# Table requests, two weight splits, one store and the last sums of a decoder layer, rearranged

### What does this kernel compute?

```python
# x: (64, 64, 128); three sublayers, each x = layernorm(x + f(x))
# 1. state-space mixer
u, z = split(x @ W_in.T, 2)
u = silu(conv3(u) + conv_b)
delta = softplus(u @ W_dt.T)
dA = exp(delta @ (-exp(A_proj)).T)
dBu = (delta @ B_proj.T) * u
xs = dA * xs + dBu                  # a scan over the 64 positions
ds = ds + u * xs                    # a second scan, from 1
y = (xs @ C_proj) * z * ds
f1 = y @ W_out.T
# 2. cross-attention on ctx, 16 heads of 64, softmax over 128 keys
# 3. mixture of experts: top 4 of 32 by router, plus a shared expert
h = silu(x @ gate_w[e].T) * (x @ up_w[e].T)
routed = sum(score[k] * (h[e_k] @ down_w[e_k].T) for k in range(4))
f3 = routed + (silu(x @ sgate_w.T) * (x @ sup_w.T)) @ sdown_w.T
```

### Which lines change?

It does five things. ScalarE asks for the table by the function Exp, where it named the set natural_log_exp_and_others, and asks for it once more ahead of dA. The splits of the shared expert's weights move from GpSimd to ScalarE (high parts) and VectorE (low parts), at the end of step 1. At the border between the groups, the first group's last store is issued after the wait for the second group's scatters and after two loads. The sums of tiles 12 to 15 are done one round earlier. In the last part, tiles 28, 29 and 30 are one piece, for the sums and for the stores.

```diff
--- before.py
+++ after.py
@@ -117,8 +117,7 @@
     rest_loads = [(t["cW"][:, :, :], w["C_proj"].rearrange("(c p) d -> p c d", p=P)), (flat(t["woT"]), w["W_out"]), (sg[:, :], w["sgate_w"]), (su[:, :], w["sup_w"]), (t["rT"][:, :], w["router_w"]), (flat(t["sdT"]), w["sdown_w"])]
     splits = [([d[:, :] for d in t["winT"]], win), ([flat(d) for d in t["aT"]], apr), ([flat(d) for d in t["bT"]], bpr),
               ([d[:, :] for d in t["sgT"]], sg), ([d[:, :] for d in t["suT"]], su)]
-    PREPARED = 11
-    SPLIT = 8
+    PREPARED = 13
 
     def four_heads(ap, n):
         half, j = n % 4 // 2, n % 2
@@ -250,7 +249,6 @@
         sp.wait_ge(s_gain, 16 * len(loads))
         sp.wait_ge(s_x1, MTT)
         sp.wait_ge(s_low, PREPARED)
-        sp.wait_ge(s_split, SPLIT)
         for sem, loads_ in ((s_first, first_loads), (s_second, second_loads), (s_heads, head_loads), (s_rest, rest_loads)):
             sp.wait_ge(sem, 16 * len(loads_))
         lead["loads"](sp)
@@ -345,7 +343,6 @@
             early = isinstance(k, int) and k < 2
             if not front:
                 pe.wait_ge(s_low, PREPARED)
-                pe.wait_ge(s_split, SPLIT)
                 pe.wait_ge(s_rest, 16 * len(rest_loads))
                 lead["values"](pe, s_cr, NC_ * MS)
             if front:
@@ -448,6 +445,7 @@
             if not front:
                 lead["latents"](act)
             if back:
+                act.preload_act_table(ACT.Exp)
                 act.wait_ge(s_ap, k + 1)
                 at_least(act, s_xs, k)
                 if isinstance(k, int) and k == 0:
@@ -458,7 +456,7 @@
                 act.wait_ge(s_cr, NC_ * (k + 2))
                 at_least(act, s_gx, k)
                 act.activation(us[1 - par][:, :], conv[:, :], ACT.Silu).then_inc(s_us, 1)
-                act.preload_act_table_set("natural_log_exp_and_others")
+                act.preload_act_table(ACT.Exp)
                 act.wait_ge(s_zp, k + 2)
                 act.activation(zs[1 - par][:, :], PZ[:, :], ACT.Copy).then_inc(s_zs, 1)
             if early and k == -1:
@@ -491,17 +489,11 @@
                 for c in range(NC_):
                     act.wait_ge(s_delta, NC_ * (k + 1) + c + 1)
                     act.activation(dh[:, c * MT:c * MT + MT], delta[:, c * MT:c * MT + MT], ACT.Copy).then_inc(s_dh, 1)
+            if early and k == 1:
+                act.wait_ge(s_rest, 16 * len(rest_loads))
+                for i in range(3, 5):
+                    split_high(act, i)
         steady(act, step)
-
-    def parts(pl):
-        pl.wait_ge(s_rest, 16 * len(rest_loads))
-        pl.wait_ge(s_split, 4)
-        late = splits[3:]
-        for (high, low), raw in late:
-            pl.tensor_tensor(high, raw[:, :], t["one"][:, 0:1].broadcast_to(list(high.shape)), ALU.mult).then_inc(s_split, 1)
-        pl.wait_ge(s_split, 4 + len(late))
-        for (high, low), raw in late:
-            pl.tensor_tensor(low, raw[:, :], high.bitcast(F32), ALU.subtract).then_inc(s_split, 1)
 
     def gpsimd(pl, lead):
         pl.memset(t["ident"][:, :], 0.0).then_inc(s_const, 1)
@@ -521,8 +513,6 @@
         def step(k, par, turn=True, front=True, back=True, out=True, late=True):
             if not turn:
                 lead["scales"](pl, k - (MS - 2))
-            if isinstance(k, int) and k == 1:
-                parts(pl)
             if late:
                 row_scales(pl, k)
             if front and not turn:
@@ -618,6 +608,9 @@
                 lower(1)
             if back and front:
                 gate_rows(dve, k, par)
+            if early and k == 1:
+                for i in range(3, 5):
+                    split_low(dve, i)
         steady(dve, step)
     sems = dict(const=s_const, dBu=s_dBu, xcz=s_xcz, h=s_h, x1=s_x1, zr=s_zr, gain=s_gain, op=s_op, gains=16 * len(loads), y=s_y, acc=s_acc)
     rest = dict(output_rows=output_rows, state_rows=state_rows, normal_rows=normal_rows, row_scales=row_scales, row_stats=row_stats,
@@ -638,7 +631,7 @@
                               bass.IndirectOffsetOnAxis(ap=rows[:, k, i:i + 1], axis=0)).then_inc(s_got, 16)
 
 
-SETS = [(4 * g, 4) for g in range(GT // 4)] + [(GT + 2 * p, 2) for p in range(6)] + [(28, 1), (29, 2), (31, 1)]
+SETS = [(4 * g, 4) for g in range(GT // 4)] + [(GT + 2 * p, 2) for p in range(6)] + [(28, 3), (31, 1)]
 LOTS = [(16, 2), (18, 2), (20, 2), (22, 2), (24, 2), (26, 2), (28, 3), (31, 1)]
 
 
@@ -984,9 +977,11 @@
                 if border and j < NB - 1:
                     keep_rows(k, store, j)
                 elif border:
+                    sp.wait_ge(s_sc[1], 16 * TOPK * GT)
+                    for i in range(2):
+                        take_rows(k, load, i)
                     keep_rows(k, store, j)
-                    sp.wait_ge(s_sc[1], 16 * TOPK * GT)
-                    for i in range(NB):
+                    for i in range(2, NB):
                         take_rows(k, load, i)
                 else:
                     if load is not None:
@@ -1910,7 +1905,6 @@
             hidden(q, 3)
             if q == SH0:
                 weights_of(1)
-            if q == SH0 + 1:
                 sums(12, 4)
             if q == 6:
                 sums(22, 2)
@@ -1935,9 +1929,8 @@
         scales(0, *ENDS[0])
         shared(NSH - 1)
         moments(*ENDS[1])
-        sums(ENDS[2][0], 1)
+        sums(*ENDS[2])
         scales(1, *ENDS[1])
-        sums(ENDS[2][0] + 1, ENDS[2][1] - 1)
         moments(*ENDS[2])
         sums(*ENDS[3])
         scales(2, *ENDS[2])
```

### What does the profiler show before the change?

One profiled execution on the slowest core, in us unless ns is written; L12 is line 12 of the kernel. 1 busy time (PEld: TensorE's weight loads), 2 busy tenths in 40 slices (PEclk: granted clock), 3 DMA queues, 4 the chain that ended last, 5 costly groups with the idle time before them and its releaser, 6 DMA issues.

```text
span 962.7 us, 19660 instructions
## 1 busy us (share of the span) xinstructions
PE 884.3 (92%) x5992; PEld 746.7 (78%) x5992; DVE 712.8 (74%) x1732; ACT 609.5 (63%) x1807; POOL 459.9 (48%) x539
## 2 busy tenths in 40 slices
PE   6899998999999999999989999999799969999970
PEld 4566666788888888888877878887699969988770
DVE  3878998766677767777678888879786636886663
ACT  6757766687777777777756777766355535543324
POOL 3001004364344434444336664535277777767773
PEclk9999999999999999999999999999999989999995
DMA  9642300000000000000000150001657758861214
GB/s 287 237 182 98 120 1 12 12 12 8 5 13 11 11 0 11 11 12 12 2 12 12 32 173 23 27 26 34 185 161 214 214 151 218 220 179 48 53 46 117
DMA packets 86935, 77.07 MB, mean 80 GB/s; under 512 B 8785, under 2 KB 76753, under 8 KB 85969
## 3 DMA queue, kind: packets, MB, share of 16 engines
q1 hardware_dynamic: 78672, 59.43, 20.7%
q0 software_dynamic: 8192, 16.79, 6.4%
HBM read 38.44 MB, written 35.65 MB: 77 GB/s over the span
## 4 chain that ended last, share of the span: by engine, by line
PE 55%; DVE 12%; POOL 12%; issue 10%; ACT 9%; DMA 1%; DVEq 0%; SPq 0%; ACTq 0%; POOLq 0%
PE PA L1082 8%; PE PZ L1090 7%; POOL xs_rows L631 7%; PE PB L941 7%; PE PU L1054 6%; PE PB L1116 4%; ACT probs L1303 4%; POOL got L637 3%; PE PA L1205 2%; PE PZ L1205 2%; DVE nmx L1703 2%; PE PU L1219 2%; PE PA L372 2%; PE PB L341 2%; PE PZ L1173 2%
## 5 line engine op out<-in xcount | busy, mean ns | idle before, releaser
L1303 ACT ACTIVATE probs<-PA,nmx 128x128 f32<-128x128 f32 x512 | 181.5, 368 | 134.2 <-DVE nmx L1703 134.1
L1465 POOL TENSOR_TENSOR pnorm<-probs,rec 128x512 f32<-128x512 f32 x90 | 94.5, 1050 | 187.0 <-DVE rec L1742 186.9
L631 POOL DMA_INDIRECT xs_rows<-xall,rows x128 | 127.8, 998 | 43.7 <-issue 36.6
L637 POOL DMA_INDIRECT got<-y_rows,rows x128 | 127.7, 998 | 43.3 <-issue 37.5
L941 PE MATMUL PB<-lat_hi,m_parts 128*128 128x256 f32 x492 | 138.7, 344 | 4.6 <-DVE lat_lo L1691 4.3
L1082 PE MATMUL PA<-kvT,qT 128*128 128x128 f32 x1024 | 134.9, 274 | 0.0
L1090 PE MATMUL PZ<-pT,kvtok 128*128 128x512 f32 x256 | 131.9, 597 | 1.5 <-DVE pT L1722 1.4
L1722 DVE COPY pT<-PB 128x512 f32<-128x512 f32 x128 | 88.1, 688 | 55.1 <-PE PB L1116 54.6
L1082 PEld LDWEIGHTS PA<-kvT,qT 128*128 128x128 f32 x1024 | 125.1, 191 | 0.8 <-issue 0.5
L1054 PE MATMUL PU<-oT_hi,n_parts 128*128 128x256 f32 x512 | 122.6, 303 | 1.2 <-DVE oT_lo L1709 0.9
L941 PEld LDWEIGHTS PB<-lat_hi,m_parts 128*128 128x128 f32 x492 | 84.3, 189 | 32.7 <-issue 21.5
(11 more groups left out here) (254 smaller groups left out, 1966.4 us busy)
## 6 DMA issues: line engine op xcount, KB each, us to landing
xs_rows<-zero_rows SPq DMA_DIRECT2D x24, 512.0 KB, 5.4
xj<-xs_rows SPq DMA_DIRECT2D x48, 256.0 KB
y_rows<-yj SPq DMA_DIRECT2D x48, 256.0 KB, 2.6
xin<-in_x_dram SPq DMA_DIRECT2D x8, 256.0 KB, 3.2
raw<-in_ctx_dram SPq DMA_DIRECT2D x32, 64.0 KB, 2.3
raw<-xall SPq DMA_DIRECT2D x32, 64.0 KB, 2.1
xs_rows<-xall,rows POOLq DMA_INDIRECT x128
w<-in_L_ffn_gate_w_dram SPq DMA_DIRECT2D x2, 1024.0 KB
```

The source lines that it names most:

```text
L631: pl.indirect_dma_start(xs_rows[g][:, :], bass.IndirectOffsetOnAxis(ap=rows[:, k, i:i + 1], axis=0), xall[:, i, :], None).then_inc(s_sc[g] ...
L637: pl.indirect_dma_start(got[:, i % GT * TOPK + k, :], None, y_rows[:, :], bass.IndirectOffsetOnAxis(ap=rows[:, k, i:i + 1], axis=0)).then_ ...
L1303: act.activation(pr[u % 2][:, c, :], psS[u % 2][:, c * P:c * P + P], ACT.Exp, bias=nmx[u % 2][:, c:c + 1], accum_out=sm[u % 2][:, c:c + 1] ...
L1465: pl.tensor_tensor(pn[u % 2][:, :, :], pr[u % 2][:, :, :], rec[u % 2][:, :].rearrange("p (c o) -> p c o", o=1).broadcast_to([P, 4, P]), AL ...
```

### How long did it take before?

| | |
|---|---|
| median of 3 runs | 962.6 us |
| profiled execution | 964.89 us, its span 962.7 us |
| PE busy | 884.3 us (92%) |
| DVE busy | 712.8 us (74%) |
| ACT busy | 609.5 us (63%) |
| POOL busy | 459.9 us (48%) |
| chain that ended last | PE 55%, DVE 12%, POOL 12%, issue 10%, ACT 9% |

### What happened to the run time?

Change in run time: +0.97%.

The changed kernel takes 973.55 us (median of 4 runs, 970.83 to 974.86), the kernel before 963.34 us beside it: ratio 1.0097, 95% interval 1.007 to 1.0122, so it is slower by 7 to 12 us. Applied to the 962.6 us of before, the ratio gives 971.9 us.

What follows compares the result with a forecast made beforehand. Bounds: TensorE and VectorE holding each other in the state-space part, GpSimd's back-to-back gathers, ScalarE at the end. 962.6 + 4.8 (loads) + 0.3 (splits) + 0.7 (border) + 1.8 (tail) = 970.2 us; predicted 970.0 us, range 965.8 to 973.0 us.

Steps and rivals of the forecast that it cites:

- A load in front of every logarithm: State-space steps, ScalarE: requesting the exponential's table alone puts an own table load before each logarithm, 1.28 us (1.30 with gap).
- the rival: Exponential's load brings the table also holding the logarithm, no load added, late store absorbed, only tail's loss: 964.4 us; no separate chance.
- 0.25 us of it shows in a steady step: Four steady state-space steps: 1.07 us spare after the logarithm hides most of the load; 0.25 us shows each, 1 us in all.
- the load ahead of dA is hidden: State-space steps: the load put before dA fits into the 1.98 us that ScalarE waits for TensorE there.
- 4.8 us for all loads: State-space part: steady steps 1 us, first step 1.8 us, last 1.3 us, second and third 0.7 us; together about 4.8 us.
- The first steps: State-space part's start: the first step, without room for the load, costs 1.8 us; the second and third add 0.7 us.
- 0.3 us for the two splits: State-space part: the two splits that leave GpSimd add some 0.3 us to one step.
- The border's store leaves 0.7 us: Token-group border: last store lands some 4 us later, delaying GpSimd's gathers; their 3.17 us wait leaves only about 0.7 us.
- The tail's 1.8 us: Kernel's end: scaling of twelve tiles waits for three summed tiles, not one; ScalarE runs without pause, so 1.8 us reaches the end.
- The earlier sums of tiles 12 to 15 are hidden: Before the last sums: moving these sums costs nothing, since VectorE idles 6.93 us there.

### Why the forecast held in its sum, and which of its steps missed

The mixer runs in steps numbered -1 to 7 of about 18.3 us each; dA is ScalarE's exponential at the start of a step, nb a small operation of GpSimd (128x4) on VectorE's statistics. The main cause of the loss of 10.2 us (973.55 against 963.34 us) is one more function table load of ScalarE in every mixer step, between the exponential and the logarithm: with only the table requests changed the kernel took 966.77 us against 962.83 us (ratio 1.0058, 1.0035 to 1.008). Behind it come a collision that the moved splits of the weights bring on, 970.6 us with table requests and splits and 967.71 us with the same splits done where the two engines wait for TensorE, and the late store at the border of the two token groups, 965.11 us against 962.83 us together with the earlier sums and the tail, which alone changed nothing (ratio 1.000). The forecast was 970.0 us with a range of 965.8 to 973.0 us. The measured ratio puts 962.6 us at 971.9 us, inside it; the median of the change's own runs, 973.55 us, lies just above.

- **A load in front of every logarithm, 1.28 us each: right.** The trace after shows it at each of the eight logarithms of steps -1 to 6, 1.28 us and 1.31 us from the end of the exponential to the logarithm. So the rival, in which the exponential's load brings the logarithm with it, is out. The Trainium skill (ScalarE: Activation LUTs, "Table sets: the hidden batching unit") says that natural_log_exp_and_others holds both functions, and the trace agrees: with that set no load stands between them. The Trainium skill's same page ("What ACT_TABLE_LOAD costs") puts a switch at about 2.66 us with a drain; here it is 1.31 us, and the measurement decides.
- **0.25 us of it shows in a steady step, the load ahead of dA is hidden: right.** Before the change VectorE was busy until 1.07 us after the logarithm's end. The steady step went from 18.30 to 18.53 us, and ScalarE still waits 0.67 us ahead of dA. Only in step 0, where it had 0.82 us to wait, some 0.5 us of that load shows. In step 6, the last with a logarithm, there is no such room, and all 1.3 us come through (with the splits in waits, dA of step 7 comes 3.27 us late and that of step 6 1.98 us, where TensorE's clock fell alike).
- **4.8 us for all loads: too much in the trace.** The first steps were put at 2.5 us. With the splits in waits, dA of step 0 is 1.9 us late, but that of step 1 only 0.85 us: before it TensorE forms the products of the attention's weights, ScalarE had 3.84 us to wait, and 1 us of the delay is taken up. The trace of that run gives 3.3 us in all; the whole times say 4 us (967.71 against 963.58) to 5.6 us (by the ratio of the table requests alone), with intervals that hold 3.5 us too.
- **0.3 us for the two splits: this step failed.** The forecast gives no working for it. The 1.2 us that they take of VectorE do fit into the 1.28 us that it waited for TensorE in the next step. What was missed is what that wait had protected. Before, VectorE's scan began 2.60 us after the end of its statistics; with the wait gone it begins 1.38 us after it, and nb falls into the scan and ends only with it: 2.03 us instead of 0.20 us. ScalarE stands 2.15 us for it, just ahead of the logarithm whose spare time the new load had already spent. Alone, the load costs 0.23 us in that step and the splits 1.24 us; both together cost 2.50 us. With the four operations moved to where both engines wait, nb takes 0.20 us again and the step 18.54 us.
- **The border's store leaves 0.7 us: the mechanism was right, the size was not.** The delay was put at 4 us, 3.2 us of it taken up by the wait that GpSimd has later, at its 65th gather. The store's issue did come 4.05 us later, but the gathers begin 4.55 us after it, where it was 3.45 us. It now stands behind two loads of 256 KB and with three more behind it; that these lengthen its way is not shown by itself. And the 3.17 us of the later wait hold only some 2.9 us, since 0.30 us stand ahead of every gather. The first gather was 5.15 us late, the 65th 2.4 us.
- **The tail's 1.8 us goes straight to the end: wrong.** The scaling of twelve tiles did start 1.7 us later after its data, but the stretch from the last store's issue to the end of the span shrank from 5.4 us to 4.1 us with the tail alone, 4.0 us with the whole change and 2.9 us with border and tail, and the tail alone measured a ratio of 1.000 (0.9984 to 1.0015). The profile shows no instruction in that stretch, so what it holds stays open; it also varies, 4.6 us in one kernel with the old tail and 5.3 to 5.4 us in the four others.
- **The earlier sums of tiles 12 to 15 are hidden.** They weren't tried alone. VectorE waits 4.99 us for the gathered rows ahead of the last sums, so nothing speaks against it.

So the sum came out near by errors on both sides, which is in part luck: 1.5 us too much for the loads by the trace and 1.8 us for the tail, against 2 us too little for the splits (2.3 us of collision by the steps, 0.3 forecast) and 1.7 us for the border. The sizes from the traces, 3.3, 2.3 and 2.4 us, make 970.6 us; the 1.3 us up to the ratio's 971.9 us are not accounted for, and its interval (969.3 to 974.3 us) holds both.

In the profiled execution of the changed kernel there is more: after TensorE's 3.02 us wait its granted clock was 0.58 from 91.0 to 94.5 us, that is at its lower level of 1.2 GHz for most of it, and step 2, in which this stands, took 22.38 us. With both table requests and splits the same wait, 3.01 us, was followed by a clock of 1.00, and the step took 20.80 us. So of the 4.08 us by which this step grew, 2.50 us are load and collision and 1.58 us go with the clock. The fall is not the change's doing in a way that these runs can show. The mean granted clock of whole runs does differ: 0.976 to 0.977 on average in the four kernels with the added loads, 0.978 to 0.980 in the others. Of the 38 runs of the kernel before beside the experiments, the nine at 0.976 or less took 964.0 us on average and the eight at 0.981 or more 961.8 us, so the difference is worth some 0.7 us, an estimate from these runs. Whether the loads bring it on stays open.

### What carries over to other kernels?

A gap between two operations of one engine can be what keeps a third engine's work clear of the next: before filling it, see what runs in it elsewhere. Price a chain's spare time once and subtract what every other part of the change takes from it: the load had 1.07 us to hide in, and the splits' delay found it spent: in that step it cost 1.24 us alone and 2.27 us on top of the load. When ScalarE alternates between exponential and logarithm, ask for the set that holds both, by name.

### What was not expected of the hardware?

A small elementwise operation of GpSimd, begun while VectorE scans two operands of SBUF, ended only with the scan. It was so in the kernel before too, in step 6 of the mixer, where ScalarE waits 2.03 us for it:

```profile
148.74 2.29 DVE L595 TENSOR_TENSOR_SCAN xs<-dA,dBu 128x1024 f32<-128x1024 f32 x1
148.91 2.12 POOL L295 TENSOR_TENSOR nb<-mn,rstd 128x4 f32<-128x4 f32 x1
...
151.05 1.65 ACT L286 ACTIVATE xall<-h,nb,rstd 128x128 f32<-128x128 f32 x4 [2.03 <-POOL nb L295]
```

Both end at 151.03 us. The Trainium skill (GPSIMD Engine Reference, "Key points") names the ground: GpSimd shares its SBUF interfaces with VectorE and contends with those of its instructions that have two SBUF inputs. The trace agrees: the scan reads dA and dBu, both in SBUF, and nb of 128x4 took 2.01 to 2.22 us when it began inside a scan, in all eight kernels, and 0.20 us outside.

TensorE's clock falls differ between executions of the same mixer code. From 49.0 to 52.5 us the granted clock was 0.79 before the change, 0.83 with the tail alone and 0.50 with border and tail, three kernels whose mixer is the same. From 161.0 to 164.5 us it was 0.70, 0.73 and at full speed, and step 6 took 20.89, 20.88 and 19.31 us.
